# Patch products of 504 and 508 columns in place of 248 and 252

## What was changed

The 127 short patches of four batches, before computed in two pieces of 63 and 64 patches (252 and 256 columns), become one piece of 508 columns. The middle patches of batches 8 to 15, before two units of 252 columns, become one unit of 504. There are 9 units instead of 10, and 432 token products instead of 576, with the same number of columns in all. `PLAN` gives half as many products to the cycles that compute the long ones. The units after the first three take the low part of the weights before the low part of x. The unit of 31 long patches (248 columns) and the middle patches of batches 0 to 7 (252 columns) stay as they are; the former, for batches 8 to 15, moves from cycles 3 and 4 to cycles 4 and 5.

```diff
-def short(g, b0):
-
-    return (0, g, ((0, 63, b0, 4), (63, 64, b0, 4))), (1, g, ((0, 63, b0, 4),))
-
-
-UNITS = (*short(0, 0), (2, 0, ((0, 31, 0, 8),)), *short(0, 4), *short(1, 0), (2, 1, ((0, 31, 0, 8),)), *short(1, 4))
+def unit(scale, g, b0, nb):
+
+    return scale, g, ((0, N_SCALE[scale], b0, nb),)
+
+
+UNITS = (unit(0, 0, 0, 4), unit(1, 0, 0, 4), unit(2, 0, 0, 8), unit(0, 0, 4, 4), unit(1, 0, 4, 4),
+         unit(0, 1, 0, 4), unit(1, 1, 0, 8), unit(2, 1, 0, 8), unit(0, 1, 4, 4))
...
-PLAN = {-2: (6, 22, 0, 0, 0), -1: (4, 8, 0, 2, 6), 0: (18, 8, 0, 10, 12), 1: (4, 10, 4, 10, 20), 2: (4, 10, 4, 10, 20),
-        3: (4, 10, 4, 10, 20), 4: (4, 10, 4, 10, 20), 5: (4, 10, 4, 10, 20), 6: (4, 10, 4, 10, 20)}
+PLAN = {-2: (3, 11, 0, 0, 0), -1: (2, 4, 0, 1, 3), 0: (18, 8, 0, 10, 12), 1: (2, 5, 2, 5, 10), 2: (2, 5, 2, 5, 10),
+        3: (2, 5, 2, 5, 10), 4: (4, 10, 4, 10, 20), 5: (4, 10, 4, 10, 20), 6: (2, 5, 2, 5, 10)}
...
-    return [(u, k, i, c) for i in range(len(pieces)) for k in range(3) for c in range(PATCHES[scale])]
+    ks = (0, 1, 2) if u < FIRST else (0, 2, 1)
+    return [(u, k, i, c) for i in range(len(pieces)) for k in ks for c in range(PATCHES[scale])]
```

## What the kernel has to compute

```python
# token part, for the three patch sizes p in (8, 16, 32), stride p // 2
n = (512 - p) // (p // 2) + 1                       # 127, 63, 31
y = einsum('bnk,dk->bnd', patches(x, p), W) + b     # k = p * 128
y = y + pos[:, :n, :] + scale_emb[i]
h = concatenate(outs, axis=1)                       # 16 x 221 x 128
# the rest
h = h + attention(layernorm(h))                     # per batch, 8 heads of 16
h = h + moe(layernorm(h))                           # 1024 tokens, top 2 of 8 experts
```

## Baseline

| what | value |
|---|---|
| time, median of 3 runs | 268.36 us (267.78 to 273.45) |
| span of the profiled execution | 265.5 us (the page gives this one figure for it; its own time is not told apart from the three runs) |
| PE busy | 251.8 us (95%), 2903 products |
| DVE busy | 216.9 us (82%) |
| ACT busy | 149.4 us (56%) |
| POOL busy | 127.5 us (48%) |
| chain that ended last | PE 63%, DVE 28%, DMA 3%, issue 2% |

### One profiled run, no edit

One profiled execution on the slowest core, in us unless ns is written; L12 is line 12 of the kernel. 1 busy time (PEld: TensorE's weight loads), 2 busy tenths in 40 slices (PEclk: granted clock), 3 DMA queues, 4 the chain that ended last, 5 costly groups with the idle time before them and its releaser, 6 DMA issues.

```text
span 265.5 us, 7314 instructions
## 1 busy us (share of the span) xinstructions
PE 251.8 (95%) x2903; PEld 217.4 (82%) x2903; DVE 216.9 (82%) x479; ACT 149.4 (56%) x244; POOL 127.5 (48%) x178
## 2 busy tenths in 40 slices
PE   8999998899899999999999999999999999998992
PEld 7899987779697989898887888897979797877671
DVE  3976679879989888889877979899888888888843
ACT  4761331825162434344345979696878788788350
POOL 4000031113257484746566054776868686856422
PEclk9999999999999999999999999999999999999999
DMA  6999300079300110101002102131313122121222
GB/s 208 417 393 468 131 1 2 0 231 317 106 24 25 31 30 28 27 18 36 22 21 72 31 20 44 28 53 29 50 31 51 31 36 36 11 38 17 32 22 44
DMA packets 17152, 21.31 MB, mean 80 GB/s; under 512 B 2392, under 2 KB 12224, under 8 KB 17088
## 3 DMA queue, kind: packets, MB, share of 16 engines
q1 hardware_dynamic: 12400, 17.68, 20.0%
q0 software_dynamic: 4336, 2.60, 7.8%
q10 hardware_dynamic: 384, 0.57, 0.7%
HBM read 16.44 MB, written 5.95 MB: 84 GB/s over the span
## 4 chain that ended last, share of the span: by engine, by line
PE 63%; DVE 28%; DMA 3%; issue 2%; POOL 1%; ACT 1%; SPq 0%; DVEq 0%; POOLq 0%; ACTq 0%
PE e_ps L1192 11%; PE s_ps L1284 11%; PE s_ps L1192 8%; PE m_ps L1398 7%; PE m_ps L1465 5%; DVE nmax L957 5%; DVE k_b L933 3%; PE m_ps L1256 2%; PE m_ps L1266 2%; DMA x_raw<-x 2%; PE e_ps L1465 2%; PE e_ps L1480 2%; DVE o_tok L983 2%; DVE q_d L923 2%; DVE x_lo L819 2%
## 5 line engine op out<-in xcount | busy, mean ns | idle before, releaser
L957 DVE TENSOR_REDUCE nmax<-s_ps 128x4 fp32r<-128x884 f32 (+1 forms) x60 | 61.7, 1069 | 9.8 <-PE s_ps L1284 9.6
L630 ACT ACTIVATE probs<-s_ps 128x888 f32<-128x888 f32 (+1 forms) x60 | 51.2, 904 | 20.3 <-PE s_ps L1284 20.3
L525 POOL DMA_INDIRECT out<-y_sb,idx_u x23 | 36.8, 1601 | 27.2 <-DMA out<-y_sb,idx_u 24.8
L463 POOL TENSOR_TENSOR var_eps<-mv,eps_t 128x2 f32<-128x2 f32 x16 | 9.1, 568 | 61.6 <-DVE mv L912 61.5
L496 POOL DMA_INDIRECT z_slots<-z,slot_u x20 | 23.4, 1172 | 15.8 <-PE s_ps L1284 11.3
L1398 PE MATMUL m_ps<-probs,v_aug 128*32 128x221 f32 (+1 forms) x480 | 25.8, 353 | 0.0
L1480 PE MATMUL e_ps<-w_now,hidT 128*128 128x128 f32 x184 | 23.2, 275 | 0.0
L1284 PE MATMUL s_ps<-k_a,q_hi 32*128 32x222 f32 (+1 forms) x252 | 19.1, 309 | 4.0 <-DVE q_lo L927 2.0
L1480 PEld LDWEIGHTS e_ps<-w_now,hidT 128*128 128x128 f32 x184 | 22.4, 192 | 0.1
L1284 PEld LDWEIGHTS s_ps<-k_a,q_hi 32*128 32x128 f32 (+1 forms) x252 | 11.9, 169 | 10.9 <-issue 3.3
L1192 PE MATMUL e_ps<-x_hi,w_hi 128*128 128x252 f32 (+2 forms) x128 | 20.6, 293 | 0.1
(11 more groups left out here) (181 smaller groups left out, 614.1 us busy)
## 6 DMA issues: line engine op xcount, KB each, us to landing
w_raw<-wt SPq DMA_DIRECT2D x6, 512.0 KB, 9.5
x_raw<-x SPq DMA_DIRECT2D x6, 512.0 KB, 10.6
w_sb<-w SPq DMA_DIRECT2D x1, 2048.0 KB, 9.9
z_slots<-z SPq DMA_DIRECT2D x1, 1518.0 KB, 13.9
zs<-z_slots SPq DMA_DIRECT2D x7, 198.0 KB, 2.7
x_raw<-x SPq DMA_DIRECT2D x4, 256.0 KB, 5.3
out<-h SPq DMA_DIRECT2D x11, 64.0 KB
c_sb<-consts SPq DMA_DIRECT2D x1, 600.0 KB, 13.2
```

The lines of the kernel that those rows point to most:

```text
L525: g.indirect_dma_start(rows, bass.IndirectOffsetOnAxis(ap=idx_u[:, at:at + 1], axis=0), y_sb[:, n % 2, i, :], None, compute_op=ALU.add).th ...
L630: s.activation(probs[0:n, blk, 2 * f:2 * f + 2].rearrange("p t u n -> p t (u n)"), s_ps[0:n, 2 * f:2 * f + 2, 0:2 * NE], ACT.Exp, scale=DH ...
L957: v.tensor_reduce(nmax[0:n, blk, 2 * f:2 * f + 2, DH:DH + 2], src, AX_X, ALU.max, negate=True).then_inc(max_ready, 1)
```

## Measured

New time over old: 0.9956, so close to no change.

| | before | after |
|---|---|---|
| time, median | 269.17 us (14 runs, 267.78 to 273.45) | 267.78 us (14 runs, 266.55 to 269.27) |
| ratio after / before, 95% interval | | 0.9956 [0.9936, 0.9976] |
| profiled execution: its time, its span | span 265.5 us | 267.78 us, span 266.0 us |
| PE busy, products | 251.8 us, 2903 | 251.3 us, 2759 |

A little faster, by 0.2 to 0.6%: 1.2 us by the ratio. The profiled span is even 0.5 us longer than before, so spans alone can't tell what the change did. Two executions stand well above the others of their kernel, 273.45 us here and one of 270.73 us among six of the changed kernel in the last experiment; the ratios leave them out.

A forecast was written before the change was run, and what follows sets the result against it. The prediction took TensorE to bound the stretch where the change acts. Savings of 0.4 us (s_ps), 1.3 us (e_ps) and at most 0.2 us (evacuations), together about 1.8 us from 268.4, gave 266.6 us, range 265.0 to 268.3.

The forecast's parts named there:

- TensorE bounds the stretch: Where the change acts, TensorE sets the time; token products hold 11% (e_ps) and 8% (s_ps) of the last-ending chain.
- the shares: Token products lying on the path: roughly 95% of the s_ps ones and 66% of the e_ps ones.
- The price of a pair: Token products on TensorE: merging a pair takes 232 ns to 212 to 221 ns, saving 11 to 20 ns, 16 in the middle.
- The weight loads that go: 144 token products removed on TensorE (24 in s_ps, 120 in e_ps), each with its weight load; no separate size.
- The evacuations: VectorE before the maxima: two pieces (0.64 us) become one, another leaves a VectorE-bound cycle; 0.2 us at most.
- The long product that might have cost 40 ns more than its pair: Rival on TensorE: operand fetch or filling a bank makes 504-column products dearer, 5.8 us more, about 274 us; slower 0.02.

The follow-up runs named there:

- the last experiment: Kernel before and changed kernel, both with the 23 indirect writes of experts' rows replaced by a GpSimd copy each: 264.93 us against 264.12 us.

## Afterwards

### Why the forecast had the direction and missed the size

The main cause of the outcome: merging 288 token products into 144 saves little, since the time of such a product goes almost by its columns alone (227 ns for one of 508 columns, 232 ns for two of 252) and their number stayed. The change gives 0.81 us (264.93 to 264.12 us with the experts' indirect writes left out of both kernels). Nearly half of it comes from VectorE: moving one evacuation alone, with no product merged, gave 0.32 us.

- **TensorE bounds the stretch.** Right in the main. A lead once won stayed, and grew: 0.58 us at cycle 3, 0.64 at cycle 4, 0.78 at cycle 6, 0.85 at cycle 7. But the start of cycle 3 was bound by VectorE. The forecast counted 102 of the 144 pairs as on the path; at 5.5 ns each these give 0.56 us, near the 0.46 us that arrived, so the shares were sound and the price was not.
- **The price of a pair: the step that failed.** 252 columns stood 116 ns apart. That was read as 105 ns of columns at one cycle each plus a gap of 11 ns for each product, and of two gaps one or more was to go: 11 to 20 ns a pair, 16 in the middle. No row showed that split. In the changed kernel 508 columns stand 227 ns apart, so a pair gives 5.5 ns. In quiet trains (16 products each, put behind the kernel's last product, where the other engines are nearly idle) 252, 380 and 508 columns took 115, 173 and 230 ns at a granted clock of 1.00: 0.453 to 0.458 ns for each column, and a line through 252 and 508 leaves a gap of 2 ns. Most of the 11 ns were part of the columns' price. Of the lead of 0.85 us at cycle 7, 0.46 are left for the products (0.85 less 0.39 from VectorE), 3 ns for each of the 144 pairs, where 1.7 us had been summed up. About 0.1 us of this lead can be chance.
- **The trace before couldn't settle it.** It has 115.9 ns for 248 columns and, in cycle 5, 8 products of 256 columns in 0.94 us (117.5 ns), a rise of 1.6 ns. One cycle a column would give 3.3 ns for these eight columns and 0.455 ns a column 3.6 ns, and start times given to 0.01 us blur a train of eight by about 1 ns a product. The split was an assumption, and the range of 11 to 20 ns a pair left no room for its being wrong.
- **The weight loads that go.** The change takes 144 of them away, and no gain of their own is seen. Products of 128 and of 64 columns, each with a new 128-column fp32r weight, both stood 112 ns apart in the quiet trains. So there is a floor of 112 ns, likely the weight load (a train with one weight kept was not run), and 252 columns stand above it at 115 ns. The Trainium skill, "TensorE: Matmul & The Clock Gate", section "LDWEIGHTS (loading the stationary operand)", has the load go by the columns of the weight divided by 1.2 GHz, an estimate of 107 ns for 128; the measured floor of 112 agrees within 5%. The Trainium skill, "TensorE: Matmul & The Clock Gate", section "Back-to-back issue gap", gives columns / 2.4 GHz + 2.5 ns for a product by itself at full clock, an estimate of 214 ns for 508 columns, and about 131 ns for 512 columns in a stream of weight loads and products; the 227 and 230 ns measured here agree with neither, and the measurement decides.
- **The evacuations: undersized.** 0.2 us at most had been given to them (the steps in which VectorE takes a finished unit out of PSUM). Two pieces made into one gave 0.07 us at cycle 2, and the evacuation that left cycle 3 gave 0.32 us. With that evacuation moved alone, no product merged, the lead jumps from 0.13 to 0.45 us at cycle 3. The one of 504 columns at cycle 4 costs nothing, since VectorE had waited 0.81 us there.
- **The long product that might have cost 40 ns more than its pair** did not come: 227 against 232.5 ns.
- **The time.** 266.6 us had been forecast from 268.36, 0.7% less; the ratio says 0.44% less, with an interval of 0.24 to 0.64%. The 0.81 us measured without the writes are 0.3%. The interval holds it, so nothing beyond it has to be explained. The profiled span grew by 0.5 us all the same: one write of experts' rows landed late near 217 us, and the lead was gone there. The kernel before shows late landings too, at other places, and a second profile of it had a span 2.0 us longer than the first. But both profiles of the changed kernel have the one near 217 us, so whether the change brings it about stays open.

Also left open: why a variant with only the short patches merged (96 products fewer) took 270.9 us, 0.8% more than before, although it was 0.46 us ahead at cycle 7. Its profile shows one load of routed rows landing after 4.4 us instead of 2.6; only the fastest of its six runs (269.2 us) has a profile. It is open, too, why a column takes 0.453 ns and not the 0.417 of a 2.4 GHz cycle, and why in the kernel 508 columns took 227 ns and 252 took 116 while the quiet trains had 230 and 115. The operands lie differently there, and other engines work beside TensorE; neither was varied by itself.

### What to carry to other kernels

Before you price merged products, get the cost of two clearly different column counts from the trace: the slope is what stays, and only what is left at zero columns, or a floor that the shorter product sits on, goes away. If the trace has no two such counts, keep a gap of nothing inside the range. Look at what stands right ahead of the bounding work on the engine that evacuates; moving one such step from a cycle without slack to one with 0.8 us of it gave 0.32 us, not far from the 0.46 us of 144 products fewer. Where times scatter by more than the change is worth, compare the time from one landmark to another that both lie ahead of the first late DMA, or leave such writes out of both kernels and time the pair. The second way doesn't tell what the change does to the writes themselves.

### What the runs showed of the hardware

- fp32r products with a new 128x128 weight each, clock granted at 1.00, in quiet trains: 112 ns for 64 and for 128 columns, 115 for 252, 173 for 380, 230 for 508. In the changed kernel: 116 for 252, 227 for 508.
- From the first to the eighth cycle the kernel before repeats to 0.02 us between two executions (97.01 and 96.99), the changed kernel to 0.03 (96.33, and 96.36 with the trains behind it). What varies is when DMAs land: the first x load (0.9 us at cycle 0) and the 23 indirect writes. Some late writes come back at the same place in a second profile (waits of 2.03 and 2.09 us near 217 us in the changed kernel, of 3.12 and 2.69 us near 165 us in the kernel before). Without these writes five runs lie within 0.4 us, with them eleven within 3.0 us.
